# Gated cross-attention: four casts and low copies put into ScalarE's order, and the output bias put into TensorE's projection

**Profiler page.** How to read it: one execution, slowest core, us unless ns; L and a number is a source line. 1 busy time by engine, 2 the same in 40 slices (tenths; PEclk the granted TensorE clock), 3 DMA queues, 4 the chain that set the end, 5 groups by cost and what they waited for, 6 DMA issues and landing times.

```text
span 1297.1 us, 29724 instructions
## 1 busy us (share of the span) xinstructions
PE 1018.9 (79%) x9299; PEld 739.2 (57%) x9300; DVE 941.3 (73%) x2061; ACT 581.6 (45%) x995; POOL 641.3 (49%) x500
## 2 busy tenths in 40 slices
PE   6668899765655665898998432489999999999996
PEld 3335555442333442455555322368888888888886
DVE  4788887849888869688886598746666666666664
ACT  1435555427876983465556165022222333333321
POOL 4246566733654544566566455024455444445444
PEclk6789999977766887999999755589999999999998
DMA  8000000022111100000000186212222323323231
GB/s 264 1 1 2 2 1 0 1 69 84 39 44 49 49 1 1 1 2 2 1 0 2 41 262 215 57 34 48 45 41 45 49 44 47 47 41 49 43 48 17
DMA packets 49295, 57.99 MB, mean 45 GB/s; under 512 B 10643, under 2 KB 43797, under 8 KB 49109
## 3 DMA queue, kind: packets, MB, share of 16 engines
q0 software_dynamic: 15168, 19.50, 9.3%
q1 hardware_dynamic: 28692, 29.35, 7.2%
q10 hardware_dynamic: 5376, 8.39, 1.8%
HBM read 40.30 MB, written 18.74 MB: 46 GB/s over the span
## 4 chain that ended last, share of the span: by engine, by line
PE 52%; DVE 28%; issue 7%; ACT 6%; POOL 4%; DMA 2%; DVEq 1%; SPq 0%; POOLq 0%; ACTq 0%
PE ps L721 16%; PE ps L735 16%; DVE WE L1056 4%; DVE area L1103 4%; PE ps L438 2%; PE ps L506 2%; PE ps L489 2%; PE ps L492 1%; PE ps L491 1%; PE ps L490 1%; DVE WE L1039 1%; PE ps L709 1%; ACT WE L858 1%; PE ps L472 1%; DVE area L1320 1%
## 5 line engine op out<-in xcount | busy, mean ns | idle before, releaser
L946 ACT ACTIVATE X<-ps,b1t 128x256 f32<-128x256 f32 x312 | 131.0, 471 | 330.5 <-PE ps L721 330.5
L1673 POOL DMA_INDIRECT out<-area x78 | 129.9, 1665 | 204.7 <-DMA out<-area 111.3
L721 PE MATMUL ps<-area,WE 128*128 128x256 f16 x1872 | 216.5, 276 | 5.7 <-DVE area L1432 3.4
L735 PE MATMUL ps<-WE,X 128*128 x1872 | 210.6, 273 | 0.0
L721 PEld LDWEIGHTS ps<-area,WE 128*128 x1872 | 183.6, 99 | 35.4 <-issue 11.1
L1579 POOL TENSOR_TENSOR area<-WE,area 128x512 f16<-128x512 f32 (+1 forms) x112 | 139.1, 1249 | 114.3 <-ACT WE L801 114.2
L735 PEld LDWEIGHTS ps<-WE,X 128*128 128x128 f16 x1872 | 181.6, 98 | 20.3
L798 ACT ACTIVATE area<-ps 128x512 f16<-128x512 f32 (+1 forms) x160 | 95.9, 599 | 139.4 <-PE ps L492 137.3
L1056 DVE TENSOR_REDUCE WE<-ps 128x8 bf16<-128x616 f32 x128 | 101.1, 795 | 39.5 <-PE ps L438 38.9
L1665 POOL DMA_INDIRECT area<-rows,area x82 | 83.8, 1022 | 65.1 <-DVE area L1468 30.3
L1451 DVE TENSOR_TENSOR X<-X 128x512 f16<-128x512 f32 x156 | 108.4, 695 | 5.4
(11 more groups left out here) (220 smaller groups left out, 1973.7 us busy)
## 6 DMA issues: line engine op xcount, KB each, us to landing
area<-ew SPq DMA_DIRECT2D x16, 512.0 KB, 3.8
area<-ew ACTq DMA_DIRECT2D x16, 512.0 KB, 5.4
rows<-area SPq DMA_DIRECT2D x8, 512.0 KB, 3.1
out<-X SPq DMA_DIRECT2D x8, 512.0 KB, 6.0
X<-x SPq DMA_DIRECT2D x3, 1024.0 KB, 11.5
area<-fw SPq DMA_DIRECT2D x2, 1024.0 KB, 11.3
area<-rows,area POOLq DMA_INDIRECT x82, 2.8
out<-area POOLq DMA_INDIRECT x78, 3.8
```

The lines of the kernel that those rows point to most:

```text
L721: last = T.matmul(ps[:, H1 + q, (m % 2) * ST:(m % 2 + 1) * ST], lw, xsT[:, par, w, c, :], start=n == 0, stop=n == 5)
L735: last = T.matmul(ps[:, YB2[s_], 0:D], hid[:, par, w, m * ST + s_ * P:m * ST + (s_ + 1) * P], rw, start=n == 0, stop=n == 3 * MC - 1)
L946: last = A.activation(gel[:, q, v * ST:(v + 1) * ST], ps[:, 1 + q, v * ST:(v + 1) * ST], ACT.Gelu, bias=b1t[:, bass.ds(e * MC + 2 * q + v, ...
L1673: G.indirect_dma_start(out, bass.IndirectOffsetOnAxis(ap=scatter_now[:, par, s_:s_ + 1], axis=0), yb[:, par, s_, :], None, bounds_check=B ...
```

**Timings so far.**

| what | value |
|---|---|
| time, median of 3 | 1297.64 us (1297.45 to 1297.73) |
| the profiled execution's own time | 1299.17 us |
| its span | 1297.1 us |
| PE busy | 1018.9 us, 79% |
| DVE busy | 941.3 us, 73% |
| ACT busy | 581.6 us, 45% |
| POOL (GpSimd) busy | 641.3 us, 49% |
| PE, DVE, ACT, POOL busy in 120 to 150 us | 27.59, 23.29, 17.69, 18.40 us |
| granted clock in 120 to 150 us | 1.00 |
| mean of the DVE copies of the low halves of x and of the context, 60 to 340 us | 692 and 678 ns |
| mean of the DVE casts of the normalised x and of the context, 60 to 340 us | 694 and 1080 ns |
| mean of the ACT copy of the high half of x, same stretch | 1012 ns |

**Reference program.**

```python
x = x + tanh(g_xattn[0]) * xattn0(layernorm(x), ctx, ctx, ...)   # 4 x 1024 queries, 77 keys, 16 heads of 16
x = x + tanh(g_ffn[0])   * bitlinear_ffn(layernorm(x), ...)
x = x + tanh(g_xattn[1]) * xattn1(layernorm(x), ctx, ctx, ...)
x = x + tanh(g_ffn[1])   * moe_ffn(layernorm(x), ...)             # 8 experts, top 2
# one attention
q = x @ Wq; k = ctx @ Wk; v = ctx @ Wv                            # layer 1 adds bq, bk, bv
a = softmax(q k^T / sqrt(16))
y = (a @ v) @ Wo + bo
```

**Patch.** The f16 cast of the normalised x (`xs[0]`), the f16 cast of the context (`cs[0]`), and the copies of the transposed low halves out of PSUM (`xT[:, 1]`, `cT[:, 1]`) go from DVE's order to ACT's. In ACT's order the low copy of x follows its high copy after slot 0, the context cast comes after slot 1, and the high and low copies of the context and the cast of the group after next come after slot 7. The bias of the output was added to X by GpSimd, multiplied by the gate beforehand; now PE starts each output accumulation with a product of ones by `bo2`, whose rows 0 and 1 hold the high and low half of the bias and whose other rows are zero.

```diff
@@ -55,7 +55,7 @@
 
 
 C_MASKK, C_MASKV, C_ONE = 0, HG, HG + 6 * NC5
-C_CODE, C_IOTA, C_END = HG + 12 * NC5, HG + 12 * NC5 + NT, HG + 12 * NC5 + NT + P
+C_CODE, C_IOTA, C_END = HG + 12 * NC5, HG + 12 * NC5 + NT, HG + 12 * NC5 + NT + P + 2
 H_IDF, H_IDB, H_UP, H_ONES, H_END = 0, P, 2 * P, 3 * P, 4 * P
 
 
@@ -65,9 +65,9 @@
 
 SLOTS = {
     "pe": {"xh": 0, "xl": 0, "q0": 1, "q1": 1, "max": (5, 6, 7, 8, 9, 10, 11, 12), "mt": 16, "ch": 10, "cl": 11, "p0": 14, "p1": 16},
-    "act": {"x": 0, "q0": 2, "q1": 2, "c": 7, "mt": 9},
-    "dve": {"x": 1, "q0": 3, "q1": 3, "max": (3, 3, 3, 4, 4, 5, 6, 7), "stats": 1, "attend": 4, "c": 6, "out": 9, "norm": 6},
-    "pool": {"c": 4, "rsqrt": 4, "bias": 5, "x": 7, "lo": (0, 1, 2, 3, 5, 7, 9)},
+    "act": {"x": 0, "ctx": 1, "q0": 2, "q1": 2, "c": 7, "xs": 7, "mt": 9},
+    "dve": {"q0": 3, "q1": 3, "max": (3, 3, 3, 4, 4, 5, 6, 7), "stats": 1, "attend": 4, "out": 9, "norm": 6},
+    "pool": {"c": 4, "rsqrt": 4, "x": 7, "lo": (0, 1, 2, 3, 5, 7, 9)},
 }
 
 
@@ -144,6 +144,7 @@
         maskone = k32[:, C_ONE:C_ONE + 6 * NC5]
         code = k32[:, C_CODE:C_CODE + NT]
         iota = k32[:, C_IOTA:C_IOTA + P]
+        row0, row1 = k32[:, C_IOTA + P:C_IOTA + P + 1], k32[:, C_IOTA + P + 1:C_IOTA + P + 2]
         GA = [0, 1]
         GF = [2, 3]
         GX = [4, 5]
@@ -154,7 +155,8 @@
         V = ar.take([B, KC * NC5, 6 * VW], F16)
         WQ = ar.take([2, KC, D], F16)
         WO = ar.take([2, KC, D], F16)
-        gbo = ar.take([D])
+        bo2 = ar.take([D], F16)
+        ones16 = ar.take([P], F16)
         xn = ar.take([GT, D])
         stats = ar.take([TB, 6])
         mv = ar.take([TB, 2])
@@ -183,6 +185,7 @@
         bvr = pr.take([D], F32, 1)
         one1 = pr.take([P], F32, 1)
         bosr = pr.take([D])
+        bhi, blo = pr.take([D], F16), pr.take([D], F16)
 
 
         fr = Arena()
@@ -466,11 +469,12 @@
                     for v in range(2):
                         t = 2 * u + v
                         o = ps[:, WT + u, v * D:(v + 1) * D]
+                        T.matmul(o, ones16, bo2, start=True, stop=False)
                         n = 0
                         for a, w in ((0, 0), (0, 1), (1, 0)):
                             for c in range(KC):
                                 last = T.matmul(o, cT[:, a, c, t * P:(t + 1) * P], WO[:, w, c, :],
-                                                start=n == 0, stop=n == 5)
+                                                start=False, stop=n == 5)
                                 n += 1
                     last.then_inc(sem("o_ps"), 1)
                 return c_hi, c_lo, lambda: project(0), lambda: project(1)
@@ -785,7 +789,7 @@
                                      KT[:, 0, g, b0 * NK:].rearrange("p (b k) -> p b k", k=NK), maskk[:, h:h + 1])
                 last.then_inc(sem("kb_ready"), 1)
 
-            def half(l, i, par, front, back):
+            def half(l, i, par, front, back, ahead):
                 gi = i + NG * l
                 qp = 1 - par
 
@@ -804,11 +808,17 @@
                     exp(n)
                     if front and n == at["x"]:
                         x_hi(gi + 1)
+                        x_lo(gi + 1)
+                    if back and n == at["ctx"]:
+                        ctx_hi(gi - 1)
                     for m in range(KC):
                         if front and n == at[f"q{m}"]:
                             q_hi(gi + 1, qp, m)
                     if back and n == at["c"]:
                         c_hi(gi - 1)
+                        c_lo(gi - 1)
+                    if ahead and n == at["xs"]:
+                        rows_hi(gi + 2)
                     if front and n == at["mt"]:
                         m_t(gi + 1, qp)
 
@@ -828,24 +838,46 @@
                 act.wait_ge(sem("cT_ps"), 2 * gi + 1)
                 A.copy(cT[:, 0, :, :], ps[:, WT, :].bitcast(F16).rearrange("p (c n) -> p c n", c=KC)).then_inc(sem("cThi_ready"), 1)
 
+            def rows_hi(gi):
+                act.wait_ge(sem("xn_ready"), gi + 1)
+                A.copy(xs[0], xn.rearrange("p t d -> p (t d)")).then_inc(sem("xhi_ready"), 1)
+
+            def x_lo(gi):
+                act.wait_ge(sem("xT_ps"), 2 * gi + 2)
+                A.copy(xT[:, 1, :, :], ps[:, WF + 1, :].bitcast(F16).rearrange("p (c n) -> p c n", c=KC)).then_inc(sem("xTlo_ready"), 1)
+
+            def ctx_hi(gi):
+                act.wait_ge(sem("pv_free"), 4 * gi + 4 + 2)
+                A.copy(cs[0], cx.rearrange("p t d -> p (t d)")).then_inc(sem("chi_ready"), 1)
+
+            def c_lo(gi):
+                act.wait_ge(sem("cT_ps"), 2 * gi + 2)
+                A.copy(cT[:, 1, :, :], ps[:, WT + 1, :].bitcast(F16).rearrange("p (c n) -> p c n", c=KC)).then_inc(sem("cTlo_ready"), 1)
+
             def batch(l, b, first=False, last=False):
-                half(l, 2 * b, 0, True, not first)
-                half(l, 2 * b + 1, 1, not last, True)
+                half(l, 2 * b, 0, True, not first, not last)
+                half(l, 2 * b + 1, 1, not last, True, not last)
 
             def attention(l):
+                g0 = NG * l
+                rows_hi(g0)
                 prep(l)
                 act.wait_ge(sem("bq_ready"), l + 1)
-                g0 = NG * l
                 x_hi(g0)
+                x_lo(g0)
                 q_hi(g0, 0, 0)
                 q_hi(g0, 0, 1)
                 late_keys()
                 m_t(g0, 0)
+                rows_hi(g0 + 1)
                 batch(l, 0, first=True)
                 with act.Fori(1, B - 1) as b:
                     batch(l, act.snap(b))
                 batch(l, B - 1, last=True)
+                ctx_hi(NG * (l + 1) - 1)
                 c_hi(NG * (l + 1) - 1)
+                c_lo(NG * (l + 1) - 1)
+
             def ffn():
                 def xq_copy(b, v):
                     act.wait_ge(sem("xqT_ps"), 2 * b + v + 1)
@@ -996,12 +1028,15 @@
                     dve.wait_ge(sem("vhi_ready"), B * l + b + 1)
                     V_.tensor_tensor(vs[0:NK, b, 1, :], ps[0:NK, 4 + b, 0:D], vs[0:NK, b, 0, :], ALU.subtract).then_inc(sem("vlo_ready"), 1)
                 dve.wait_ge(sem("prep_in"), 16 * PREP_DMAS * (l + 1))
-                V_.tensor_scalar(gbo, bosr, gsc[:, GX[l]:GX[l] + 1], None, ALU.mult).then_inc(sem("bq_ready"), 1)
+                link(V_.tensor_scalar(bhi, bosr, WS, None, ALU.mult))
+                link(V_.scalar_tensor_tensor(blo, bosr, WS, bhi, ALU.mult, ALU.subtract))
+                link(V_.tensor_scalar(blo, blo, row1, None, ALU.mult))
+                V_.scalar_tensor_tensor(bo2, bhi, row0, blo, ALU.mult, ALU.add)
+                V_.memset(ones16, 1.0).then_inc(sem("bq_ready"), 1)
                 for n, (w, dst) in enumerate(((0, WQ), (3, WO))):
                     dve.wait_ge(sem("whi_ready"), 2 * l + n + 1)
                     V_.scalar_tensor_tensor(dst[:, 1, :, :], wraw[:, w, :, :], WS, dst[:, 0, :, :],
                                             ALU.mult, ALU.subtract).then_inc(sem("wsplit"), 1)
-                x_lo(NG * l)
                 for b in range(B // 2):
                     for g in range(KC):
                         last = V_.tensor_tensor(KB[:, b, 0, g, :].rearrange("p (h k) -> p h k", k=NK),
@@ -1037,12 +1072,7 @@
                 for t in range(GT):
                     xt = X[:, t + GT * i, :] if isinstance(i, int) else X[:, bass.ds(i * GT + t, 1), :]
                     ins = V_.tensor_scalar(xn[:, t, :], xt, mv[:, t, 0:1], rstd[:, t:t + 1], ALU.subtract, ALU.mult)
-                link(ins)
-                V_.tensor_copy(xs[0], xn.rearrange("p t d -> p (t d)")).then_inc(sem("xhi_ready"), 1)
-
-            def x_lo(gi):
-                dve.wait_ge(sem("xT_ps"), 2 * gi + 2)
-                V_.tensor_copy(xT[:, 1, :, :], ps[:, WF + 1, :].bitcast(F16).rearrange("p (c n) -> p c n", c=KC)).then_inc(sem("xTlo_ready"), 1)
+                ins.then_inc(sem("xn_ready"), 1)
 
             def q_lo(gi, par, m):
                 dve.wait_ge(sem("qhi_ready"), KC * gi + m + 1)
@@ -1072,17 +1102,8 @@
                                                rec[:, u, t, :].unsqueeze(2).to_broadcast([P, HG, HD]), ALU.mult)
                     ins.then_inc(sem("pv_free"), 1)
 
-            def ctx_hi(gi):
-                dve.wait_ge(sem("pv_free"), 4 * gi + 4 + 2)
-                V_.tensor_copy(cs[0], cx.rearrange("p t d -> p (t d)")).then_inc(sem("chi_ready"), 1)
-
-            def ctx_lo(gi):
-                dve.wait_ge(sem("cT_ps"), 2 * gi + 2)
-                V_.tensor_copy(cT[:, 1, :, :], ps[:, WT + 1, :].bitcast(F16).rearrange("p (c n) -> p c n", c=KC)).then_inc(sem("cTlo_ready"), 1)
-
             def add_out(l, gi, i, u):
                 dve.wait_ge(sem("o_ps"), 2 * gi + u + 1)
-                dve.wait_ge(sem("xb_ready"), gi + 1)
                 xt = X[:, bass.ds(i * GT + 2 * u, 2), :]
                 V_.scalar_tensor_tensor(xt, ps[:, WT + u, :].rearrange("p (t d) -> p t d", t=2), gsc[:, GA[l]:GA[l] + 1], xt,
```

(18 more changed lines are left out.)

**Predicted.** Each group was taken as bound by DVE to the end of slot 8's split, then by PE's order with one ACT copy. Groups +8 us, layer 0's batches -5 us and start waits about 1 us gave 1302 us, range 1288 to 1317.

**Outcome.** New time over old: 1.0128, so slower.

The changed kernel takes 1316.14 us (median of four, 1309.18 to 1316.84) against 1297.55 us (median of four, 1297.27 to 1297.73): 18.6 us more, a ratio of 1.0128 with a 95% interval of 1.0098 to 1.0158. The forecast of 1302 us had the direction, and the time lies at the upper end of its range; the loss is four times the one forecast. The profiled execution took 1316.35 us.

A forecast was written before the change was run, and what follows sets the result against it.

The forecast's parts named there:

- The first maximum comes about 0.9 us later, because ACT's new work stands ahead of the query copies: ACT's queue before the query copies: second copy ends near 175.8, not 174.3, first maximum starts about 0.9 us later.
- Only 1.2 of the 3 us taken off DVE lie in its full stretch: DVE, fifth maximum to end of slot 8's split: only two of the four removed operations, 1.2 us, lie there.
- ACT waits for DVE's norm after slot 7, so slot 8's split ends 0.3 to 1.0 us later, 0.7 us a group: ACT after slot 7: norm wait and 1.0 us cast delay slot 8's exponentials; split 0.3 to 1.0 us later.
- Bias products in PE are free: PE in each group: four bias products, some 0.1 us of issue each, fall where PE waits for slot 8's split.
- Waits at the layers' starts add about 1 us: Starts of the layers: waits there were put at about 1 us added to the time.
- Layer 0's first and last batch give back 5 us: Layer 0's first and last batch carry other DVE work: four groups give back about 1.2 us each, -5 us.
- the 8 us of the groups: Slot 8's split ending later in the groups: 0.7 us in each of 12 groups, +8 us.

**Why the direction was right and the size was not.**

**The main cause.** ACT's new work stands ahead of work that a whole group of 512 queries waits for. The change puts 1.0 us of low copy and 1.1 us of context cast into ACT's order between its copy of the high half of x out of PSUM (the high copy) and the two query copies. Those query copies start a chain on which the next group hangs: DVE's low halves of the query, the group's eight row maxima on DVE, the norm, slot 8's split (the subtraction that makes the low half of the exponentials), PE. The first maximum came 7.57 us after the high copy instead of 6.50, and an inner group took 26.95 us instead of 26.14. With the context cast alone moved two slots later, behind the query copies, a group took 26.0 us and the kernel 1300.6 us, against 1316.1 us for the full change and 1298.0 us for the kernel before. The low copy was still ahead of the query copies there, and the first maximum came 6.63 us after the high copy; so it is the context cast that costs.

With the casts and copies moved but the bias left on GpSimd the kernel took 1307.0 us with groups of 27.02 us; with the bias moved alone 1302.1 us with groups of 26.1 us. So the order on ACT costs 0.8 to 0.9 us in each group, some 8 to 9 us of the 18.6, and the bias 4.2 us by itself. The two add up to 13.2 us; the other 5 us appear in the full change and in none of its variants, and are open (below).

The Trainium skill bears on this in Perfetto Trace Analysis, in the section Tensor Engine Instruction: ACT, DVE and GpSimd take their instructions strictly first in, first out. The traces agree: the query copies sat behind 1.1 us of cast whose result GpSimd began to use only 4.4 us after it was done (cast ended at 175.49, GpSimd's subtraction started at 179.89).

**Taking each step.**

- *The first maximum comes about 0.9 us later, because ACT's new work stands ahead of the query copies.* Right: it came 1.07 us later, and from the start of the high copy to the end of the query copies it was 6.0 us instead of 4.6, close to the 1.5 us worked out for the second query copy's end.
- *Only 1.2 of the 3 us taken off DVE lie in its full stretch.* Right in kind: from the first maximum to the end of slot 8's split it went from 15.44 to 15.16 us, so that little of it was left.
- *ACT waits for DVE's norm after slot 7, so slot 8's split ends 0.3 to 1.0 us later, 0.7 us a group.* The wait was there (DVE idle 1.39 us before the split), and the loss per group measured 0.8 us. But that the two figures agree is partly luck, since the wait is not what costs: with the cast of x moved behind slot 8 the split ended 2.6 us earlier and the group took 26.7 us instead of 26.95, and with the context cast moved the same wait of 1.39 us stood in a group of 26.0 us. Measured from the high copy the split did end 0.8 us later, but all of it through the later first maximum: after that it came 0.28 us sooner than before (15.16 us against 15.44). PE's own order arrives at slot 8's values at that moment anyway (15.06 us after the first maximum where the split was early, 15.23 us in the full change). I had counted DVE's chain and not PE's beside it.
- *Bias products in PE are free.* Right for an inner group: 26.1 us with the bias moved alone. The preparation of the bias was left out of the sum.
- *Waits at the layers' starts add about 1 us.* This is the term that was mis-sized most: up to the first maximum of the first batch, layer 0 lost 1.8 us and layer 1 5.2 us. And it was not ACT's waits that lost them. With the casts on ACT and the bias left on GpSimd these two stretches were 1.3 and 0.8 us shorter than before. Most of the loss is that of the bias preparation, four dependent DVE operations of 0.28, 1.33, 1.12 and 1.34 us instead of one of 0.76: moved alone, the bias made layer 1's start 2.5 us longer (30.7 us against 28.2 to the first maximum) and layer 0's 2.2 us; on top of the casts it made layer 1's 3.8 us longer (30.8 us against 27.0). In the profiled run another 2.2 us went with a lower granted clock behind layer 1's first maximum: 23.4 us at 0.59, where the kernels with the context cast or the cast of x moved, with the same order there, took 21.1 us at 0.73. The group behind it took 27.9 us at 0.94 against 26.4 us at 1.00 with the bias left on GpSimd, 1.5 us more. The bias moved alone shows the same 1.5 us (26.6 us at 0.94, against 25.1 us at 1.00 before), so those are not peculiar to this trace.
- *Layer 0's first and last batch give back 5 us.* Too much: the first group of the first batch took 32.8 us instead of 34.1, and from the last group's first maximum to layer 1's first statistics it was 0.9 us less (253.4 us instead of 254.3), 2.2 us together.

**The sum.** In the two traces: 1.8 us at layer 0's start and 7.9 us at layer 1's with its first group (3.7 of them with a lower clock), 8.1 us in the ten periods between, 1.6 us after the last first maximum, less 2.2 us given back: 17.2 us, by which the span grew. The forecast's sum held the 8 us of the groups, right in size, and neither the bias preparation nor the part that stays open. The time lies 0.9 us inside the stated range of 1288 to 1317 us, and that it does is partly luck.

**What stays open.** Four rearrangements gained 5 to 6 us more than their own mechanism explains: the context cast moved (15.5 us gained, 9.5 explained), the start casts on DVE (6.9 gained, 1 to 2.5 explained), the cast of x after slot 8 (7.9 gained, about 2 explained), the bias back on GpSimd (9.1 gained, 4.2 explained by the bias moved alone). All four are differences to the same four times of the full change, of which one was itself 7 us below the other three. A lower clock is the cause that suggests itself, but the record does not show it: the mean granted clock of the four executions was 0.879, 0.886 and 0.881 in the three longer ones and 0.884 in the shortest, and only 2.2 us in the one trace are seen to go with the clock where the variants with the same order did not lose them. In layer 0 it was the other way round: the same stretch took 21.1 us at 0.73 in the full change and 22.3 us at 0.65 in the two variants with the same order. Nor does the open part lie in one place: against the sum of what the two parts of the change did alone, the trace of the full change has those 2.2 us, about 2 us more at the two layer starts and about 3 us more after the last first maximum, most of it the feed-forward network, which the change did not touch (611.5 us, against 609.8 before and 608.9 and 609.2 with either part alone), less about 2 us in the groups and between the layers. So 5 to 6 of the 18.6 us have no cause shown. No experiment held the clock fixed, and the full change was not timed again beside its variants, so a difference between chips or occasions is not excluded either.

**What to carry to other kernels.**

Before moving work from a busy engine to one that is half idle, ask what stands behind the new work in that engine's order, not how busy it is: ACT was 45% busy, and a cast of 1.1 us in the wrong slot cost 0.95 us every group, while the same instruction two slots later cost nothing. A wait on the engine that you have been following is only worth what the other engines leave of it, so follow PE's order to the same point before pricing it. And count the one-off preparation that a "free" fold needs: four small dependent operations outweighed all the products that they fed.

**What the hardware showed.**

A DVE operation with two SBUF inputs is held up by a GpSimd operation that is already at work. The same split of 128x512 took 0.67 us when GpSimd was idle and 1.84 us when GpSimd's subtraction had started 0.84 us before it (2.23 us in the kernel before, where it started 0.45 us before it). In the full change it ended 0.55 us after GpSimd's operation, nearly its own length when alone, so it hardly worked beside it. So it was with every split of 128x512 on DVE that began while GpSimd subtracted, 35 of them between 95 and 235 us in four traces: whatever it took, from 0.93 to 2.23 us, it ended 0.54 to 0.56 us after GpSimd's operation. That is what the Trainium skill says in SBUF — State Buffer, under Who interferes with whom: such a pair shares one port, and the later instruction is blocked until the first is done. The traces agree. The bias preparation seems to have met the same: operations on 128x256, half as many elements as the split that took 0.67 us, took 1.12 to 1.34 us beside GpSimd's key products; no run took them with GpSimd idle.

The granted clock behind a layer's first maximum differed between kernels whose order there is the same: in layer 1 0.59 in one trace and 0.73 in two others, worth 2.2 us of a stretch of 23.4; in layer 0 0.73 in that trace and 0.65 in the two, worth 1.2 us the other way.
